# A fused transformer block on one core: a second output bank, six banks on the way into the expert phase, and a reordered way to the first gather

## The chip, the cores and the metric

The kernel runs on one core of one Trainium2 chip. The metric is the device time of one execution in microseconds; the times are medians over several executions. A profiled execution gives the rows.

## The reference

Four stages are fused:

```python
h = tok(x)          # per image: 1024 grid points of a 128x128x64 map, 8 learned sampling points each,
                    # bilinear sampling (4 corners), 8-head attention of each point over its samples
h = concat([h, txt(...)])        # 77 text tokens per image: table lookups, projection, layer norm
h = h + attn(layernorm(h))       # two-layer residual MLP; its weights take one AdamW step on the
                                 # gradient summed over all tokens, then it runs on the queries
h = h + ffn(layernorm(h))        # 6 experts (64-64-64), router 64-32-6, softmax, top 2, weighted sum
```

The sampling of an image is `v00*(1-wx)*(1-wy) + v01*wx*(1-wy) + v10*(1-wx)*wy + v11*wx*wy` at 8192 places, which depend on the image's own features through a small network (matrix, layer norm, gelu, matrix). The gradient needs all tokens before the queries can be processed, so the experts cannot start before the last image is sampled.

## The kernel before

Tokens lie in nine slots of 128x512 floats (eight images and the text). All arithmetic is fp32. The core's engines each run a list of instructions in order and hand over through semaphores.

**The way to the first gather.** SyncE issues four transfers: `w_early` (parameters), `xref` (the four corner values of image 1's reference grid, 1 MB), `txt_i` (text indices) and `w_late`. VectorE clears buffers (L1283 to L1293), makes the text row numbers (L1296), on which GpSimd's ten text gathers wait, centres two parameters (L1302 to L1304), and weighs `xref` into `xrefw` in one 128x2048 operation (`weigh_reference`, L1134). TensorE transposes and sums the four corners (stage `qf`, L745), ScalarE copies the result to `qfT`, and TensorE runs `off1` (first matrix of the sampling network) and `qry` (the queries). `points_round` on VectorE does the layer norm (r = 2), the gelu's parts ("gelu_arg" and 3), and the positions, corners, fractions, the four weights per place and the row numbers (r = 4, L1170 to L1186). `og` and `off2` are the two TensorE stages between. `rows_live` publishes the row numbers, and GpSimd begins.

**The image loop.** Each of eight images has eight chunks of 128 points. For each chunk GpSimd issues eight indirect DMAs (L695), 128 rows of 1 KB each, into one of `RING = 4` places of `gath`, once the chunk that held the place has been weighed (semaphore `weighed`). VectorE multiplies a chunk by its weights in one 128x2048 operation (`weigh`, L1362) into one of two `gathw` buffers; TensorE sums the corners while transposing (`sum_corners`, L873, into `b_smp`); ScalarE copies to `smpT`; TensorE makes keys and values (`keys_values`, L884 and L885), which waits also for the attention of an earlier chunk (`attended`, the write of `h_all` at L1273); VectorE does scores and attention. Between these, the engines run the previous image's MLP forward and backward pass and the next image's way to its row numbers. `AUX` names the stages that take the three `b_aux` banks in turn.

**After the loop.** The last attention, the last image's MLP pass, the sum of gradients and the weight update (`updated`) run one after another. `keep_busy` issues filler matmuls (L831) in TensorE's pauses.

**The expert phase.** `phase23_tensor`, `phase3_scalar` and `phase23_vector` run 31 rounds. The orders `PE_ROUNDS`, `ACT_ROUNDS` and `DVE_ROUNDS` are written out by hand: for round t three lists, worked through at three places of the round; -1 is what comes ahead of round 0. Their entries are (operation, slot): `z1`, `z2` the updated MLP's matmuls, `g1`, `g2` their tanh and copy on ScalarE, `s1`, `k1`, `h1`, `s2`, `h2` VectorE's parts of it; `ce`, `sq`, `uc`, `va`, `ev`, `ns`, `rb`, `u2` the second layer norm (`ns` for a batch of slots, `BATCH`); `rh`, `rc`, `lg`, `la`, `sh`, `ex`, `be`, `se`, `ga`, `we`, `r3`, `rt` the router, from hidden layer to the two shares of each token, which `rt` copies and sends to memory (`rout_out`) and SyncE reads back, spread over 64 partitions, as `shares`. Each TensorE operation of these lists takes `b_aux[0]` or `b_aux[1]` in turn and waits until the operation two places before has been read. Of the expert work, unit t is slot t // 3 with one pair of experts: `l1(t)` in round t into the two banks of `b_kv` (L399), `l2(t, x)` in round t + 1 into `b_v[1]` or `b_smp` (L409), the product with the shares `e2r` on VectorE in round t + 3 (L655), and `l3(t, x)` in round t + 4 (L428). x is the half of the array's rows (64 of 128) that the matmul reads. `eb3(s)` (L416) opens the sum of slot s in the one output bank `b_aux[2]` and waits until VectorE has added the sum of slot s - 1 to `h_of(s - 1)` (L661, `y_done`); the second half of a unit waits for the first (`l3_half`). SyncE stores each finished slot.

```python
def eb3(s):
    after(pe, y_done, s)
    pe.wait_ge(cread("r3"), s + 1)
```

## Time and profile before

| | |
|---|---|
| Median of 3 runs | 908.38 us (908.12 to 915.03) |
| Profiled execution | 903.81 us |
| Its span, first to last instruction | 901.9 us |
| TensorE busy, mean granted clock | 663.7 us (74%), 0.896 |
| VectorE busy | 681.0 us (76%) |
| ScalarE busy | 320.1 us (35%) |
| GpSimd busy | 503.5 us (56%) |
| Chain that ended last, by engine | POOL 54%, issue 19%, PE 17%, DVE 7% |
| First gather of image data issued | 29.52 us |
| Last gathered data landed | 680.65 us |
| First matmul of the expert phase | 726.88 us |

All times are microseconds from the span's start. PE is TensorE, PEld its weight loads, DVE VectorE, ACT ScalarE, POOL GpSimd, SP SyncE. fp32 matmuls and transposes appear as two records each where the operand is passed twice. The granted clock is a share of 2.4 GHz. Busy time is the union of an engine's instructions; register, branch, semaphore and DMA-issuing instructions are not in it, except the indirect DMAs of GpSimd.

### The profile page before, as it was taken

Reading aid. Unit: us, or ns where it says so; the run is one execution under the profiler, and the core shown is the slowest. Engines: PE = TensorE matmul, PEld = TensorE weight load, DVE = VectorE, ACT = ScalarE, POOL = GpSimd, SP = SyncE. Lnnn points to the kernel's source line nnn. Section 1 sums busy time; section 2 is a strip of 40 time slices with the busy share of each in tenths; the row PEclk is TensorE's granted clock in tenths of the full one; section 3 lists DMA queues with packets and bytes.
Section 4 is the critical chain, followed back from the end, with each engine's and each line's share of the span. In section 5 each row is a group of like instructions: output and inputs, shape, how many; then the busy total and the mean of one; then the engine's idle time right before and its main releaser. Section 6 shows DMA issues by size and latency. Waiting matters only on the chain.

```text
span 901.9 us, 12272 instructions
## 1 busy us (share of the span) xinstructions
PE 663.7 (74%) x3867; PEld 480.0 (53%) x3867; DVE 681.0 (76%) x1489; ACT 320.1 (35%) x828; POOL 503.5 (56%) x526
## 2 busy tenths in 40 slices
PE   3276766776667668667676767776678889999997
PEld 3275655556646556665575657556557544333321
DVE  6588878786888779778878878786889577786632
ACT  1143124223322332241343124223322366575662
POOL 4577777777777777777777777777770000000000
PEclk9998789898799988897988786898889999999997
DMA  6243343334333433433343343333330000456463
GB/s 217 64 153 106 102 142 111 105 101 150 105 103 101 151 105 101 149 105 104 103 151 105 99 138 118 105 101 104 105 103 18 0 1 0 100 126 157 117 155 93
DMA packets 32478, 96.38 MB, mean 107 GB/s; under 512 B 9788, under 2 KB 9868, under 8 KB 31176
## 3 DMA queue, kind: packets, MB, share of 16 engines
q0 software_dynamic: 24896, 67.35, 24.8%
q1 hardware_dynamic: 7344, 28.54, 10.9%
q10 hardware_dynamic: 216, 0.22, 0.1%
q8 instruction: 11, 0.18, 0.1%
q14 instruction: 11, 0.09, 0.0%
HBM read 93.49 MB, written 2.58 MB: 107 GB/s over the span
## 4 chain that ended last, share of the span: by engine, by line
POOL 54%; issue 19%; PE 17%; DVE 7%; DMA 1%; ACT 1%; POOLq 1%; SPq 0%; DVEq 0%; ACTq 0%
POOL gath L695 54%; PE b_aux L428 4%; PE b_kv L399 3%; PE b_v L409 2%; PE b_aux L416 1%; PE b_smp L831 1%; PE b_aux L365 1%; PE b_aux L369 1%; PE b_aux L359 1%; DMA gathw<-rout_out 1%; PE b_aux L766 1%; PE b_aux L362 0%; PE b_smp L409 0%; PE b_aux L384 0%; PE b_aux L745 0%
## 5 line engine op out<-in xcount | busy, mean ns | idle before, releaser
L695 POOL DMA_INDIRECT gath<-x_pairs,row x512 | 493.6, 964 | 164.3 <-issue 155.8
L873 PE MATMUL b_smp<-w_early,gathw 128*128 128x128 f32 x1024 | 174.1, 342 | 162.9 <-DVE gathw L1362 162.9
L873 PEld LDWEIGHTS b_smp<-w_early,gathw 128*128 128x128 f32 x1024 | 155.8, 179 | 194.6 <-DVE gathw L1362 151.3
L1362 DVE TENSOR_TENSOR gathw<-gath,b_w 128x2048 f32<-128x2048 f32 x64 | 146.3, 2286 | 117.2 <-DMA gath<-x_pairs,row 116.6
L927 ACT ACTIVATE smpT<-b_smp 128x512 f32<-128x512 f32 x64 | 38.2, 597 | 280.5 <-PE b_smp L873 280.5
L884 PE MATMUL b_kv<-w_early,smpT 128*128 128x128 f32 x512 | 109.7, 298 | 34.8 <-DVE h_all L1273 24.6
L884 PEld LDWEIGHTS b_kv<-w_early,smpT 128*128 128x128 f32 x512 | 83.9, 205 | 50.7 <-ACT smpT L927 49.9
L1267 DVE TENSOR_REDUCE ho<-av 128x64 f32<-128x512 f32 x66 | 64.8, 982 | 0.0
L428 PE MATMUL b_aux<-gath,w_late 64*64 64x512 f32 x216 | 61.3, 645 | 2.1 <-PE b_aux L428 2.0
L885 PE MATMUL b_v<-w_early,smpT 128*128 128x128 f32 x256 | 54.2, 297 | 0.0
L655 DVE TENSOR_TENSOR gath<-gath,gathw 128x512 f32<-128x512 f32 x54 | 35.2, 686 | 25.1 <-PE b_aux L428 22.1
L885 PE MATMUL b_kv<-w_early,smpT 128*128 128x128 f32 x256 | 50.5, 280 | 0.0
L1250 DVE TENSOR_TENSOR qk<-b_kv,qry 128x512 f32<-128x512 f32 x65 | 44.4, 683 | 0.1
L1262 DVE TENSOR_REDUCE score<-qk 128x64 f32<-128x512 f32 x65 | 43.8, 675 | 0.0
L885 PEld LDWEIGHTS b_v<-w_early,smpT 128*128 128x128 f32 x256 | 43.8, 214 | 0.0
L885 PEld LDWEIGHTS b_kv<-w_early,smpT 128*128 128x128 f32 x256 | 39.8, 196 | 0.0
L766 PE MATMUL b_aux<-t_uT,w_late 128*128 128x512 f32 x72 | 36.4, 609 | 0.0
L515 ACT ACTIVATE gath<-b_kv,w_late 128x1024 f32<-128x1024 f32 x27 | 30.1, 1116 | 6.3 <-PE b_kv L399 6.1
L399 PE MATMUL b_kv<-q_all,w_late 64*128 64x512 f32 x108 | 30.5, 641 | 0.0
L409 PE MATMUL b_smp<-gath,w_late 64*64 64x512 f32 x108 | 29.7, 626 | 0.0
L409 PE MATMUL b_v<-gath,w_late 64*64 64x512 f32 x108 | 29.0, 614 | 0.0
L745 PE MATMUL b_aux<-w_early,xrefw 128*128 128x128 f32 x144 | 20.1, 300 | 11.9 <-DVE xrefw L1134 11.9
(304 smaller groups left out, 1176.4 us busy)
## 6 DMA issues: line engine op xcount, KB each, us to landing
gathw<-rout_out SPq DMA_DIRECT2D x54, 256.0 KB, 5.0
xref<-x_ref SPq DMA_DIRECT2D x9, 1024.0 KB, 4.9
gath<-x_pairs,row POOLq DMA_INDIRECT x512, 2.7
tokens_out<-h_all SPq DMA_DIRECT2D x9, 256.0 KB, 2.1
w_late<-late SPq DMA_DIRECT2D x1, 1897.5 KB, 9.7
w_early<-early SPq DMA_DIRECT2D x1, 616.0 KB, 3.6
rout_out<-xref ACTq DMA_DIRECT2D x9, 24.0 KB
txt_cat<-txt_table,txt_row POOLq DMA_INDIRECT x5, 3.2
```

Source lines behind the costliest of these rows:

```text
L399: last = pe.matmul(e1_bank[:, b * COLS:(b + 1) * COLS], par("ew1")[half[b], p * P:(p + 1) * P], q_of(s)[half[b], :], start=True, stop=True)
L409: last = pe.matmul(e2_bank[x][half[k], :], par("ew2")[half[x], p * C:(p + 1) * C], e1[half[x], t % 2, b * COLS:(b + 1) * COLS], start=True ...
L428: last = pe.matmul(y_bank[half[k], :], par("ew3")[half[x], p * P + k * C:p * P + (k + 1) * C], e2r[half[x], t % 2, x ^ k, :], start=False, ...
L695: pool.indirect_dma_start(dst, None, table, bass.IndirectOffsetOnAxis(ap=index.bitcast(U32), axis=0), engine_sem=index_used).then_inc(done ...
L766: return pe.matmul(dst[:, :], w, src[:, :], start=True, stop=True)
L873: last = pe.matmul(b_smp[:, j * 128:(j + 1) * 128], gathw[:, c % 2, k, j * 128:(j + 1) * 128], ident, is_transpose=True, start=(k == 0), s ...
L884: pe.matmul(b_k[:, cols], smpT[:, c % 2, cols], par("wk2"), start=True, stop=True)
L885: last = pe.matmul(b_v[c % 2][:, cols], smpT[:, c % 2, cols], par("wv2"), start=True, stop=True)
L1250: dve.tensor_tensor(qk[:, :].rearrange("p (n c) -> p n c", n=POINTS), b_k[:, :].rearrange("p (n c) -> p n c", n=POINTS), qry[:, c * C:(c + ...
L1262: raw = step(dve.tensor_reduce(sc.rearrange("p n h -> p (n h)"), qk[:, :].rearrange("p (m d) -> p m d", d=DH), AX, ALU.add))
L1267: summed_values = step(dve.tensor_reduce(ho[:, :], av[:, :].rearrange("p (n c) -> p c n", n=POINTS), AX, ALU.add))
L1362: dve.tensor_tensor(gathw[:, c % 2, :, :].rearrange("p k (n c) -> p n k c", n=POINTS), gath[:, c % RING, :, :].rearrange("p n (k c) -> p n ...
```

## The change

- `EARLY` gives `wq2`, `wk2` and `wv2` to `LATE`: `w_early` has 848 columns instead of 1232. `txt_i` is sent first. The query matmuls and their copy come after `off2` and after `w_late` has landed; filler matmuls stand ahead of `qf` (4) and in the old place of `qry` (7).
- VectorE's clearing of buffers is split: part at once, part after `refb`, part after the first row numbers. Fractions and weights ("shares" in `points_round`) come after the row numbers.
- Weighing is done in four pieces of 128x512, for the reference (whose layout changes to pairs first) and for each chunk; TensorE waits for each piece. The last chunk of an image has a semaphore for each pair of gathers.
- Ahead of round 0 the operations of the lists take six banks in turn: `b_aux[0]`, `b_aux[1]`, `b_v[1]`, `b_smp` and both of `b_kv`. The three orders are new; 35 instead of 19 TensorE operations come ahead of round 0.
- The sums of even and odd slots go to two banks, `b_aux[2]` and `b_w`. In the last three units the second halves go to a bank of their own (`y_last`), without a wait for the first halves, and VectorE adds both.

Of the orders only the new lists up to the first rounds are shown.

```diff
-EARLY = [("ident", 128), ("wq2", 128), ("wo1", 2 * HID), ("wo2", 128), ("wk2", 128), ("wv2", 128),
-         ("bo1", 128), ("lng", 128), ("lnb", 128), ("bo2", 128), ("refw", 32), ("refpx", 16)]
-LATE = [("mk", 128), ("mv", 128), ("mlr", 128), ("mq", 128), ("mw1", 128), ("mw2", 128), ("mw2t", 128),
+EARLY = [("ident", 128), ("wo1", 2 * HID), ("wo2", 128), ("bo1", 128), ("lng", 128), ("lnb", 128), ("bo2", 128), ("refw", 32), ("refpx", 16)]
...
-LATE = [("mk", 128), ("mv", 128), ("mlr", 128), ("mq", 128), ("mw1", 128), ("mw2", 128), ("mw2t", 128),
+LATE = [("wq2", 128), ("wk2", 128), ("wv2", 128), ("mk", 128), ("mv", 128), ("mlr", 128), ("mq", 128), ("mw1", 128), ("mw2", 128), ("mw2t", 128),
...
-        e1_bank, e2_bank, y_bank = b_kv, [b_v[1], b_smp], b_aux[2]
+        e1_bank, e2_bank, y_bank = b_kv, [b_v[1], b_smp], [b_aux[2], b_w]
...
+        LAST, y_last = UNITS - EPAIRS, e1_bank[:, 0:COLS]
...
+        PE_ROUNDS = {-1: ([("z1", 0), ("z1", 1), ("z1", 2), ("z1", 3), ("z2", 0), ("z1", 4), ("z1", 5), ("z2", 1), ("z2", 2), ("ce", 0), ("va", 0), ("z2", 3), ("ce", 1), ("z2", 4), ("z2", 5), ("ce", 2), ("va", 1), ("va", 2), ("rb", 0), ("ce", 3), ("z1", 6), ("rh", 0), ("ce", 4), ("lg", 0), ("va", 3), ("z1", 7), ("rb", 1), ("rb", 2), ("z1", 8), ("rh", 1), ("rh", 2), ("va", 4), ("lg", 1), ("ce", 5), ("z2", 6)], [], []),
+                     0: ([], [("va", 5)], []),
+                     1: ([("z2", 7)], [], [("z2", 8), ("r3", 0)]),
+                     2: ([], [("lg", 2)], []),
+                     3: ([("rb", 3), ("rb", 4)], [("rb", 5), ("rh", 3)], []),
...
+        ACT_ROUNDS = {-1: ([("g1", 0), ("g1", 1), ("g1", 2), ("g2", 0), ("g1", 3), ("g1", 4), ("g2", 1), ("g2", 2), ("sq", 0), ("g1", 5), ("g2", 3), ("uc", 0), ("sq", 1)], [], []),
+                      0: ([("uc", 1), ("sq", 2), ("uc", 2), ("g2", 4), ("g2", 5), ("rc", 0), ("sq", 3), ("uc", 3), ("g1", 6), ("sq", 4), ("uc", 4), ("g1", 7), ("rc", 1), ("rc", 2), ("g1", 8), ("ex", 0), ("sq", 5), ("uc", 5), ("g2", 6)], [("g2", 7)], []),
+                      1: ([("ga", 0)], [], [("g2", 8), ("rt", 0)]),
...
+        DVE_ROUNDS = {-1: ([("s1", 0), ("k1", 0), ("s1", 1), ("h1", 0), ("h1", 1), ("s1", 2), ("s2", 0), ("k1", 1), ("s1", 3), ("k1", 2), ("h2", 0), ("h1", 2), ("s1", 4), ("k1", 3), ("s2", 1), ("h2", 1), ("s2", 2), ("s1", 5), ("k1", 4), ("h1", 3), ("k1", 5), ("ev", 0), ("h2", 2)], [], []),
+                      0: ([], [("ns", 0), ("s2", 3), ("h1", 4), ("h2", 3), ("u2", 0), ("ev", 1), ("s2", 4), ("ev", 2)], []),
+                      1: ([], [], [("h2", 4), ("ns", 1), ("ev", 3), ("h1", 5), ("la", 0), ("u2", 1), ("u2", 2), ("s2", 5), ("h2", 5), ("s1", 6), ("sh", 0), ("k1", 6), ("s1", 7), ("s1", 8), ("k1", 7), ("be", 0), ("se", 0), ("k1", 8), ("ev", 4), ("ev", 5), ("we", 0), ("ns", 2), ("la", 1)]),
+                      2: ([], [], [("la", 2), ("sh", 1), ("u2", 3), ("h1", 6), ("u2", 4), ("be", 1)]),
...
-        cbank = {x: b_aux[k % 2] for k, x in enumerate(CAUX)}
+        EMPTY = [b_aux[0], b_aux[1], b_v[1], b_smp, b_kv[:, 0:COLS], b_kv[:, COLS:2 * COLS]]
+        LEAD = len(PE_ROUNDS[-1][0])
+        place = {x: k % len(EMPTY) if k < LEAD else k % 2 for k, x in enumerate(CAUX)}
+        cbank = {x: EMPTY[place[x]] for x in CAUX}
+
+        def last_in(k, ops):
+
+            same = [x for x in ops if place[x] == k]
+            return same[-1] if same else None
...
+            def wait_read(op):
+                if op is not None:
+                    pe.wait_ge(u2_done if op[0] == "rb" else cread(op[0]), op[1] + 1)
+
             def c1(name, s):
 
                 n = s + 1
                 at = CAUX.index((name, s))
-                if at >= 2:
-                    before, sb_ = CAUX[at - 2]
-                    pe.wait_ge(u2_done if before == "rb" else cread(before), sb_ + 1)
+                wait_read(last_in(place[(name, s)], CAUX[:at]))
                 dst = cbank[(name, s)]
...
+                if t == 0:
+                    wait_read(last_in(4, CAUX[:LEAD]))
+                    wait_read(last_in(5, CAUX[:LEAD]))
...
             def eb3(s):
-                after(pe, y_done, s)
+                after(pe, y_done, s - 1)
                 pe.wait_ge(cread("r3"), s + 1)
-                pe.matmul(y_bank[:, :], par("eb3", ROUT), routT[:, s % GROUP, :], start=True, stop=False,
+                pe.matmul(y_bank[s % 2][:, :], par("eb3", ROUT), routT[:, s % GROUP, :], start=True, stop=False,
                           skip_group_check=True).then_inc(sem("eb3_made"), 1)
 
             def l3(t, x):
-                p = t % EPAIRS
+                s, p = t // EPAIRS, t % EPAIRS
                 if x == 0:
                     for y in range(2):
                         pe.wait_ge(e2r_done[y], t + 1)
-                    after(pe, l3_made, t)
+                    after(pe, l3_made, min(t, LAST))
+                elif t < LAST:
+                    pe.wait_ge(l3_half, t + 1)
                 else:
-                    pe.wait_ge(l3_half, t + 1)
+                    pe.wait_ge(e1_done, UNITS)
+                dst = y_last if x == 1 and t >= LAST else y_bank[s % 2]
                 for k in range(2):
-                    last = pe.matmul(y_bank[half[k], :], par("ew3")[half[x], p * P + k * C:p * P + (k + 1) * C],
-                                     e2r[half[x], t % 2, x ^ k, :], start=False,
+                    last = pe.matmul(dst[half[k], :], par("ew3")[half[x], p * P + k * C:p * P + (k + 1) * C],
+                                     e2r[half[x], t % 2, x ^ k, :], start=(x == 1 and t == LAST),
                                      stop=(x == 1 and p == EPAIRS - 1), skip_group_check=True)
                 last.then_inc(l3_half if x == 0 else l3_made, 1)
...
+            def l3_over(n):
+                after(dve, l3_made, n)
+                if n > LAST:
+                    dve.wait_ge(l3_half, n)
...
-                        after(dve, l3_made, u - 1)
+                        l3_over(u - 1)
...
-                    dve.wait_ge(l3_made, EPAIRS * (s + 1))
-                    dve.tensor_tensor(h_of(s), h_of(s), y_bank[:, :], ALU.add).then_inc(y_done, 1)
+                    l3_over(EPAIRS * (s + 1))
+                    if s == SLOTS - 1:
+                        link(dve.tensor_tensor(h_of(s), h_of(s), y_last, ALU.add))
+                    dve.tensor_tensor(h_of(s), h_of(s), y_bank[s % 2][:, :], ALU.add).then_inc(y_done, 1)
...
+            sp.dma_start(txt_i[:, :], txt_idx).then_inc(txt_in, 16)
             sp.dma_start(w_early[:, :], early).then_inc(params_in, 16)
-            sp.dma_start(xref[:, :, :, :].rearrange("p k n c -> p (k n c)"), x_ref[0]).then_inc(ref_in, 16)
-            sp.dma_start(txt_i[:, :], txt_idx).then_inc(txt_in, 16)
+            sp.dma_start(xref[:, :, :, :, :].rearrange("p j k n c -> p (j k n c)"), x_ref[0]).then_inc(ref_in, 16)
             sp.dma_start(w_late[:, :], late).then_inc(late_in, 16)
...
-                    pool.wait_ge(weighed, i * CHUNKS + (PRIME + c - RING + 1))
+                    pool.wait_ge(weighed, i * (PAIRS * CHUNKS) + (2 * PRIME + PAIRS * (c - RING + 1)))
...
+                        done = gathered_last[n // 2] if c == CHUNKS - 1 else gathered[c % RING]
+                        gather(gath[:, c % RING, n, :], x_pairs, row[:, k:k + 1], done, used)
...
-                    pe.wait_ge(ref_used, now("ref"))
                     for j in range(PAIRS):
+                        pe.wait_ge(ref_weighed, now("weighed") + j)
                         for k in range(4):
                             last = pe.matmul(dst[:, j * 128:(j + 1) * 128],
-                                             xrefw[:, k, 2 * j:2 * j + 2, :].rearrange("p a c -> p (a c)"),
+                                             xrefw[:, j, k, :, :].rearrange("p a c -> p (a c)"),
                                              ident, is_transpose=True, start=(k == 0), stop=(k == 3))
...
+                    pe.matmul(b_smp[:, 0:256], ident, w_early[:, lng_at:lng_at + 256], start=True, stop=True)
 
 
             pe.wait_ge(params_in, 16)
             first = lambda name: PRIME + 1
+            keep_busy(4)
             for name in AUX_Q:
+                if name == "qry":
+                    keep_busy(7)
+                    continue
                 points_stage(name, AUX_Q, first, None)
             pe.wait_ge(late_in, 16)
+            points_stage("qry", AUX_Q, first, None)
...
-                    pe.wait_ge(weighed, i * CHUNKS + (PRIME + c + 1))
                     pe.wait_ge(smp_copied, i * CHUNKS + (PRIME + c))
                     for j in range(PAIRS):
+                        pe.wait_ge(weighed, i * (PAIRS * CHUNKS) + (2 * PRIME + PAIRS * c + j + 1))
                         for k in range(4):
                             last = pe.matmul(b_smp[:, j * 128:(j + 1) * 128],
                                              gathw[:, c % 2, k, j * 128:(j + 1) * 128], ident,
...
-                dve.tensor_tensor(xrefw[:, :, :, :].rearrange("p k n c -> p (k n) c"),
-                                  xref[:, :, :, :].rearrange("p k n c -> p (k n) c"),
-                                  bc(refw, C), ALU.mult).then_inc(ref_used, 1)
+                for j in range(PAIRS):
+                    dve.tensor_tensor(xrefw[:, j, :, :, :], xref[:, j, :, :, :],
+                                              bc(refw.rearrange("p (k n) -> p k n", k=4)[:, :, 2 * j:2 * j + 2], C),
+                                              ALU.mult).then_inc(ref_weighed, 1)
...
+                    step(dve.scalar_tensor_tensor(row_next[:, :], corner[:, :, 1], float(W), corner[:, :, 0],
+                                                  ALU.mult, ALU.add))
+                if r == "shares":
...
-            step(dve.memset(grad[:, :], 0.0))
             step(dve.memset(bias_sums[:, :], 0.0))
-
-            for name in ("k1t", "dz2t", "dz1t", "dz2", "dz1", "u"):
+            step(dve.memset(var[:, :, :], 1.0))
+            for name in ("k1t", "dz2t", "dz1t"):
                 step(dve.memset(T[name][:, :], 0.0))
-            for tile in (b_k, b_v[0], b_v[1], qry, h_all[:, 1, :]):
-                step(dve.memset(tile[:, :], 0.0))
-            step(dve.memset(prob[:, :, :, :], 1.0))
-            step(dve.memset(var[:, :, :], 1.0))
             dve.wait_ge(txt_in, 16)
             sync()
             dve.scalar_tensor_tensor(txt_row[:, :], txt_i[:, 0:TXT_CHUNKS], float(TXT_ROWS),
                                      txt_i[:, TXT_CHUNKS:2 * TXT_CHUNKS], ALU.mult, ALU.add).then_inc(rows_txt, 1)
+            step(dve.memset(grad[:, :], 0.0))
...
+            for tile in (T["dz2"], T["dz1"], T["u"], b_k, b_v[0], b_v[1]):
+                step(dve.memset(tile[:, :], 0.0))
...
+            points_round("shares", first, None)
             dve.wait_ge(rows_b, PRIME + 1)
...
+            for tile in (qry, h_all[:, 1, :]):
+                step(dve.memset(tile[:, :], 0.0))
+            step(dve.memset(prob[:, :, :, :], 1.0))
...
-                    if c < RING:
+                    if c == RING - 1:
+                        dve.wait_ge(gathered[c], i * (16 * POINTS) + 16 * POINTS)
+                    elif c < RING:
                         dve.wait_ge(gathered[c], i * (2 * 16 * POINTS) + 16 * POINTS)
-                    else:
+                    elif c < CHUNKS - 1:
                         dve.wait_ge(gathered[c % RING], i * (2 * 16 * POINTS) + 2 * 16 * POINTS)
                     dve.wait_ge(summed, i * CHUNKS + (PRIME + c - 1))
-                    dve.tensor_tensor(gathw[:, c % 2, :, :].rearrange("p k (n c) -> p n k c", n=POINTS),
-                                      gath[:, c % RING, :, :].rearrange("p n (k c) -> p n k c", k=4),
-                                      bc(wts[:, c, :].rearrange("p (n k) -> p n k", k=4), C), ALU.mult
-                                      ).then_inc(weighed, 1)
+                    for j in range(PAIRS):
+                        if c == CHUNKS - 1:
+                            dve.wait_ge(gathered_last[j], i * (2 * 16) + 2 * 16)
+                        two = slice(2 * j, 2 * j + 2)
+                        dve.tensor_tensor(gathw[:, c % 2, :, j * 128:(j + 1) * 128].rearrange("p k (n c) -> p n k c", n=2),
+                                          gath[:, c % RING, two, :].rearrange("p n (k c) -> p n k c", k=4),
+                                          bc(wts[:, c, j * 8:j * 8 + 8].rearrange("p (n k) -> p n k", k=4), C), ALU.mult
+                                          ).then_inc(weighed, 1)
...
                     if r == 4:
+                        points_round("shares", now, None)
```

## Rows read from the trace of the kernel before

**Rows 1.** The page, costliest groups: busy, mean ns, idle before, releaser.

```profile
L695 POOL DMA_INDIRECT gath<-x_pairs,row x512 | 493.6, 964 | 164.3 <-issue 155.8
```

**Rows 2.** One image: PE, PEld, DVE, ACT, POOL busy; clock, DMA share, GB/s.

```profile
343.00:424.00 81.00, 56.86 (x355) 48.60 (x354) 64.31 (x131) 24.91 (x79) 61.53 (x64) 0.88 0.38 117
```

**Rows 3.** Timeline to the first gather: start, duration, engine, line, tiles.

```profile
4.57 1.02 DVE L1291 MEMSET b_kv<- 128x512 f32 x2
...
9.51 2.29 DVE L1134 TENSOR_TENSOR xrefw<-xref,b_w 128x2048 f32<-128x2048 f32 x1
...
11.94 3.65 PE L745 MATMUL b_aux<-w_early,xrefw 128*128 128x128 f32 x16 [11.94 <-DVE xrefw L1134]
...
18.29 0.29 DVE L1144 TENSOR_TENSOR oh<-b_aux,w_early 128x128 f32<-128x128 f32 x1 [5.82 <-PE b_aux L738]
...
24.27 0.45 PE L758 MATMUL b_aux<-w_early,oh 128*128 128x128 f32 x1 [4.15 <-DVE oh L1163]
...
27.09 0.29 DVE L1179 TENSOR_TENSOR frac<-px,corner 128x128 f32<-128x128 f32 x1
...
28.13 0.21 DVE L1186 SCALAR_TENSOR_TENSOR row_next<-corner 128x64 f32<-128x64 f32 x1
...
29.52 0.95 POOL L695 DMA_INDIRECT gath<-x_pairs,row  x1 [8.54 <-DVE row L1192]
```

**Rows 4.** Two DMA issues, w_early then xref: time from issue to landing.

```profile
DMA to landing us min/median/max: 3.6/3.6/3.6
...
L672 SPq DMA_DIRECT2D xref<-x_ref x1: 408/408/408, 1.2 to 1.2; - x1
...
DMA to landing us min/median/max: 6.0/6.0/6.0
```

**Rows 5.** Timeline at the end of the loop, around the last weighing.

```profile
680.68 2.29 DVE L1362 TENSOR_TENSOR gathw<-gath,b_w 128x2048 f32<-128x2048 f32 x1
...
682.88 0.68 DVE L1250 TENSOR_TENSOR qk<-b_kv,qry 128x512 f32<-128x512 f32 x1
...
683.02 1.97 PE L873 MATMUL b_smp<-w_early,gathw 128*128 128x128 f32 x16 [1.02 <-DVE gathw L1362]
683.48 0.26 DVE L1255 TENSOR_REDUCE ha<-prob 128x8 f32<-128x64 f32 x1
...
686.45 0.46 PE L884 MATMUL b_kv<-w_early,smpT 128*128 128x128 f32 x2 [1.03 <-DVE h_all L1273]
```

**Rows 6.** Busy time in stretches of the expert phase, columns as in rows 2.

```profile
729.40:773.90 44.50, 40.66 (x148) 16.36 (x148) 37.50 (x107) 31.33 (x54) 0.00 (x0) 0.92 0.08 21
726.90:777.10 50.20, 45.83 (x166) 18.67 (x166) 40.27 (x113) 34.91 (x60) 0.00 (x0) 0.93 0.14 33
781.50:785.50 4.00, 4.00 (x26) 1.07 (x24) 3.62 (x14) 2.83 (x5) 0.00 (x0) 1.00 0.03 6
893.00:894.00 1.00, 1.00 (x4) 0.00 (x0) 0.00 (x0) 0.00 (x0) 0.00 (x0) 0.50 0.00 0
```

**Rows 7.** VectorE's waits from 729.4 to 774: total us, times, longest.

```profile
DVE lg L579 <- PE b_aux L384: 1.5, 1, 1.5
DVE top L615 <- ACT pe_ L492: 1.5, 1, 1.5
```

**Rows 8.** Timeline of TensorE at the first third-layer matmuls.

```profile
777.09 0.65 PE L428 MATMUL b_aux<-gath,w_late 64*64 64x512 f32 x2
777.10 0.65 PE L409 MATMUL b_smp<-gath,w_late 64*64 64x512 f32 x2
```

**Rows 9.** TensorE's waits from 726.8 us to the end.

```profile
PE b_aux L416 <- DVE h_all L661: 2.2, 4, 0.8
```

**Rows 10.** Timeline of the tail.

```profile
887.48 1.12 PE L416 MATMUL b_aux<-xref,w_late 12*128 12x512 f32 x2 [0.79 <-DVE h_all L661]
...
894.71 4.00 PE L428 MATMUL b_aux<-gath,w_late 64*64 64x512 f32 x8 [0.16 <-PE b_aux L428]
...
898.76 0.69 DVE L661 TENSOR_TENSOR h_all<-h_all,b_aux 128x512 f32<-128x512 f32 x1 [6.57 <-PE b_aux L428]
```

101 lines of the change are left out of this document (50 added, 51 removed), and 30 rows, old and new, of tables (DVE_ROUNDS, PE_ROUNDS).

## The prediction

> **What bounds the kernel now.** I read the page first, then the image loop in windows, then the timeline of the two ends. The page's costliest group is GpSimd's gather: 512 of them at 964 ns, with 155.8 us of issue gaps, about 0.30 us each [rows 1]. That is 1.27 us a gather and 649 us of the span's 901.9, and the group's other idle time (8.5 us) lies ahead of the first one: once begun, GpSimd waits for nobody. In 81 us of the loop, one image, VectorE is busy 64.3 us and TensorE 56.9 [rows 2], so both have room. The kernel is therefore three pieces end to end: the way to the first gather, 29.52 us [rows 3]; 512 gathers, which no edit here shortens; and from the last landing (680.65) to the end, 221 us, in which first VectorE's chain and then TensorE set the pace. An edit is worth what it takes out of the first and the third piece.
>
> **The way to the first gather.** Before, VectorE begins weighing the reference rows at 9.51, after seventeen memsets and the parameter work, though the rows were issued at 1.22 and landed 6.0 us later, at 7.2 [rows 3, 4]. The change takes 192 KB out of the transfer ahead (w_early landed 3.6 us after its issue at 0.75 [rows 4]) and puts txt_i in front of it, one issue of 0.46 us: these about cancel, so parameters land at 4.4 and reference rows at 7.2. VectorE's parameter work (1.9 us, the stretch that ended at 9.5) is over at 6.3, so the weighing starts at 7.2, 2.3 us earlier. It is now four slices at 0.60 each (priced below), done at 7.85 to 9.65.
> TensorE took 3.65 us for the 16 transposes of the reference here, and 1.97 for the same 16 transposes late in the loop [rows 3, 5]: on the way in it runs at half pace, although the windows give a granted clock of 1.00 there, so I go by the durations. The four new filler matmuls are 8 passes of 256 columns; from transposes of 128 columns at 0.21 to 0.23 a pass I estimate 0.43 a pass, 3.4 us, from 4.4 to 7.8, just as the first slice comes. At half pace the transposes then end at 11.5 instead of 15.6. From there to VectorE's read of the hidden layer it was 18.29 - 15.60 = 2.7 us [rows 3], so 14.2. But VectorE has new work ahead of that read: after the last slice 0.8 for refb, and six memsets that come later than before, at 0.51 to 0.54 each (two of 128x512 took 1.02 [rows 3]), 3.2 in all: it is free at 13.7, so these are just covered, by 0.5 us. If TensorE were at full pace it would be VectorE that is late and 13.7 would stand. Gain at this point 4.1 (half pace) to 4.6.
> The seven fillers behind off1 replace the query's matmuls and take 14 passes, 6.0 us at half pace. TensorE's next step came 24.27 - 18.29 = 5.98 us after VectorE's read [rows 3], so they fit with nothing to spare; I allow a loss of 0.3. At the end, the four operations from 27.09 to 28.13 that make the weights now stand behind the row numbers: 1.04 less on the path [rows 3]. The query matmuls, their copy and the moved memsets (some 1.2 us) now lie ahead of the first weighing of a gathered chunk. That may come 2 us later relative to the gathers, and costs nothing, because the ring holds four chunks, 40 us of gathers, and the text gathers, ten at 1.25, are over by about 17. Sum: 4.1 + 1.04, plus 0.3 for a clock that rises part-way, minus 0.1: 5.4; bounds 4.2 and 6.6. The first gather starts at about 24.1.
> On this the Trainium skill ("TensorE: Matmul & The Clock Gate", Part 1) says that the array starts at half rate and that sustained work releases it. By that the fillers would lift the clock before the transposes, and the end of this piece would come at 6.0 instead of 5.4; the rows show TensorE at half pace through its work up to 20.1 with a gap of 0.75 us in it, which neither proves nor refutes it for an unbroken run.
>
> **The loop.** 64 weighings become 256 slices and 8 of the reference become 32. A 128x2048 weighing takes 2.20 us to the start of the next operation, a 128x512 one 0.60 [rows 5]: four slices cost 0.2 more; by durations (2.29 against four of 0.68) it is 0.43. VectorE has 16.7 us free per image [rows 2], so up to 3.9 us more per image is covered. GpSimd's wait for the ring is the same in other units. Gain and loss 0.
> At the end of the loop that cover is gone. VectorE goes straight from image 8's seventh chunk to the last weighing at 680.68, as the data land (680.65), so the finer waits on the last chunk find nothing to start early. TensorE can begin at the first slice, but what the next keys and values wait for is VectorE's h_all: at 686.45 TensorE had sat idle 1.03 us for it [rows 5]. So the slices only cost: two weighings, 0.4 (0.2 to 0.9). 
>
> **The expert phase's way in.** Before, TensorE alternates two banks and waits for readers. I looked at who is behind. From 729.4 to 773.9 VectorE is busy 37.5 of 44.5 us, and its gaps are mostly links of its own short chains; its true waits come to 4.1, of which 3.0 are the two shown [rows 6, 7]. So VectorE bounds this stretch, and six banks can at best remove those 4.1. In the new order VectorE has more ahead of the first expert product: s1, k1 of slots 7 and 8, h1 6 and u2 of 3 and 4 (seven operations at 0.66), two ev (0.4), the normalisation of batch 2 (4.0: from 781.5 to 785.5 [rows 6]), less one se (1.9): 7.1 more. The first product moves from 773.9 to 773.9 - 4.1 + 7.1 = 776.9, and the first third-layer matmul from 777.09 [rows 8] to 778.3. By then TensorE has done z2 of 6 to 8 (2.9), va 5 (1.0), three rb (1.4) and rh 3 (0.5) that used to come later: 5.7. Net 5.7 - 1.2 = 4.5 if no VectorE wait is left, 0.4 if all stay. TensorE's clock was 0.93 over 726.9 to 777.1 [rows 6], 3.5 us lost; falls may come again, but with VectorE the bound TensorE has some 4 us to hide them. I take 3.0, since new hand-overs will leave a third of the waits. Behind it TensorE is busy nearly all the time, so work done earlier comes off the end.
>
> **Two output banks.** eb3 of a slot waited for the addition of the slot before: 2.2 us in four waits, 0.8 of them the last one [rows 9]; the second bank removes this. 1.2 for the first three (0.5 to 1.4).
> At the tail, eb3 starts at 887.48 after that 0.79 wait, and then six halves run one after another, since both halves of a unit add into one bank; a unit took 4.00 us at half clock (granted 0.50 at 893) [rows 6, 10]. Elsewhere third-layer and second-layer matmuls, which read the two row halves of the array and write two banks, start within 0.01 us of each other and both run 0.65 [rows 8]. Now the second halves of the last three units go to y_last. New tail: eb3 886.7 to 887.8; unit 24 both halves at once until 888.9; unit 25, whose product is ready at 888.6, until 890.1; VectorE's last product pair from 889.0 to 890.3; unit 26 until 891.5; then two additions instead of one, linked, 0.7 each: 892.9, against 898.76 + 0.69 = 899.45: 6.5. The clock's fall came at about 891.3; if it comes before unit 26 is over, or one unit still runs serially, 1 to 2 are lost. I take 6.0 (4.0 to 6.6).
>
> **Sum.** 5.4 - 0.4 + 3.0 + 1.2 + 6.0 = 15.2 us against the profiled execution's 903.81 (span 901.9), which gives 888.6. The median of the runs shown is 908.38, 4.6 above it, without a row that says why; the same subtraction from it gives 893.2, and this I predict. About 1%, 9 us, is what a measurement of this kernel can tell from no change.
>
> **The rivals.**
> (a) The way in is VectorE's, and all its waits stay: the third term is 0.4, the time 895.8. For it: 37.5 of 44.5 busy. Against: the two largest waits are for TensorE and ScalarE results that the new order puts further ahead. 0.17.
> (b) Fillers lift TensorE's clock on the way in: the first term 6.0 to 6.6, so 892.3. Against it: half pace up to 20.1. 0.15.
> (c) Separate banks don't make the last halves run together, because both come from one instruction stream in which a product arrives late: the tail yields only the wait and part of the clock, 2.0, the time 897.2. Against: rows 8. 0.12. That the freed banks do nothing at all would be (a) and (c) together, about 899.8.
> (d) Slower: the slices make VectorE the loop's bound, and the ring runs full. Place: rounds 0 to 7 of each image, where GpSimd would wait for weighed. 36 slices an image stand against 16.7 us of room, so it decides from 0.46 us of extra cost per slice, and to be 1% slower (24 us over eight images, 3.0 each) it takes 0.55. The nearest rows say 0.05 to 0.11. Time 918. 0.04.
> (e) Smaller losses add up, each term at its low end (4.2 - 0.9 + 0.4 + 0.5 + 4.0 = 8.2): 900.2. 0.08.
> My forecast has 0.44.
>
> **How the numbers follow.** Below 899.3 lie the forecast, (a), (b) and most of (c): 0.86. Within 1%: (e) and the rest of (c), 0.10. Slower: 0.04. The range reaches from all high ends (6.6 - 0.2 + 4.5 + 1.4 + 6.6 = 18.9, so 889.5, with 2 us off for the 4.6 us between profile and median) to (e): 887.5 to 900.5.
>
> **What would show it.** The first gather at 24 instead of 29.5; GpSimd's group in the loop unchanged at 1.27 us a gather and without a wait for VectorE; the stretch from the last landing to the weights' update 0.4 longer; the first third-layer matmul about 51.5 us after the first z1 (50.2 before) with more done; no wait of eb3 for h_all; in the tail halves starting in pairs and some 4 us from eb3 to the last matmul instead of 11.3. The prediction is wrong if any GpSimd wait for VectorE appears in the loop, if VectorE's new memsets delay the hidden layer, or if TensorE idles before the first product for shares that are late.

## The result and the profile after

The changed kernel takes 895.37 us (median of 4 runs, 893.45 to 896.8) against 908.25 for the kernel before on the same chip (4 runs); the ratio is 0.988, with a 95% interval of 0.983 to 0.993, so the gain is clear of none and small. Some executions of the program fall into a slower state, and the ratios here leave those out, so they need not be the quotient of the medians. The profiled execution has a span of 892.7 us against 901.9. The 9.2 us between the spans divide like this:

| stretch | before | after | gain | forecast |
|---|---|---|---|---|
| start to first gather | 29.52 | 23.70 | 5.8 | 5.4 |
| first to last gather's start | 648.07 | 642.53 | 5.5 | 0 |
| last gather's start to first z1 | 49.29 | 50.18 | -0.9 | -0.4 |
| first z1 to the end of the span | 175.0 | 176.3 | -1.3 | 10.2 |

The median came within 3 us of the forecast, but these lines add up to some 9 us of the 15.2 forecast. The profiled execution, 894.84 us, is 6.2 above the 888.6 that the prediction gave for it. The two medians lie 12.9 us apart, the two profiled executions 9.0, and no row accounts for the difference. Two of the four lines were wrong: the loop gave what I had not seen, and the expert phase gave back less than nothing.

**The start.** Timeline to the first gather, start, duration, engine and line (compare [rows 3]):

```profile
7.58 2.48 DVE L1173 TENSOR_TENSOR xrefw<-xref,b_w 128x512 f32<-128x512 f32 x4 [0.69 <-DMA xref<-x_ref]
8.68 3.15 PE L774 MATMUL b_aux<-w_early,xrefw 128*128 128x128 f32 x16
...
12.58 1.08 PE L767 MATMUL b_aux<-w_early,qfT 128*128 128x32 f32 x8 [0.75 <-ACT qfT L965]
13.61 0.48 DVE L1354 MEMSET b_v<- 128x512 f32 x1
14.01 0.27 DVE L1183 TENSOR_TENSOR oh<-b_aux,w_early 128x128 f32<-128x128 f32 x1
...
22.56 0.39 DVE L1234 TENSOR_SCALAR row<-row_next,row_base 128x32 int32<-128x32 f32 x2
...
23.70 1.05 POOL L723 DMA_INDIRECT gath<-x_pairs,row  x1 [7.58 <-DVE row L1234]
```

The transposes L774 run beside the weighing L1173 instead of behind it, the hidden layer is in its bank by about 13.6, and VectorE, still at its memsets, reads it at 14.01. So VectorE is the later of the two, by some 0.3 us, where the prediction had its memsets just covered.

**The loop.** On the page, the group of the gathers (compare [rows 1]):

```profile
L723 POOL DMA_INDIRECT gath<-x_pairs,row x512 | 487.8, 953 | 163.3 <-issue 155.4
```

The time between gathers is the same, but the mean gather is 953 ns instead of 964, and 512 times 11 ns is 5.6 us: all of the gain. One by one, nearly all gathers take 0.94 to 0.96 us in both traces. In before 21 take over 1.1 us, in after 5; over 0.97 us it is 38 and 28.

**The expert phase.** Busy time in stretches from the first z1 to the end, columns PE, PEld, DVE, ACT, POOL, then TensorE's granted clock, DMA share and GB/s (compare [rows 6]):

```profile
732.00:748.00 16.00, 14.79 (x66) 8.14 (x68) 13.46 (x41) 9.59 (x19) 0.00 (x0) 0.89 0.00 1
748.00:755.00 7.00, 5.04 (x26) 2.38 (x22) 6.44 (x19) 5.11 (x11) 0.00 (x0) 1.00 0.01 4
755.00:771.00 16.00, 10.87 (x24) 3.96 (x25) 6.89 (x30) 4.48 (x7) 0.00 (x0) 0.51 0.00 0
771.00:781.00 10.00, 10.00 (x47) 3.68 (x47) 4.45 (x14) 6.66 (x10) 0.00 (x0) 0.93 0.46 115
781.00:890.00 109.00, 105.43 (x640) 33.34 (x636) 69.24 (x164) 66.58 (x96) 0.00 (x0) 1.00 0.58 142
```

From 755 to 771 no engine works much. TensorE is at 0.51, its level of 1.2 GHz, and even so has idle time. The timeline of TensorE, ScalarE and VectorE there shows one chain, each link with what released it:

```profile
749.75 0.27 PE L395 MATMUL b_v<-w_late,rhT 128*128 128x24 f32 x1
...
752.64 0.20 DVE L635 TENSOR_REDUCE top<-pe_ 128x8 f32<-128x48 f32 x1
...
756.68 0.16 DVE L589 TENSOR_SCALAR cvar<-b_aux 128x8 f32<-128x8 f32 x1
756.89 1.87 PE L380 MATMUL b_aux<-w_late,t_sq 128*128 128x2 f32 x8 [2.41 <-DVE cvar L589]
758.62 2.05 PE L373 MATMUL b_aux<-q_all,nw 128*128 128x512 f32 x2
760.71 0.69 ACT L485 ACTIVATE t_sg<-b_aux,hnb 128x512 f32<-128x512 f32 x1 [5.08 <-PE b_aux L373]
761.87 0.21 ACT L514 ACTIVATE top<-top 128x8 f32<-128x8 f32 x1
762.11 0.17 DVE L646 TENSOR_SCALAR top<-top 128x8 f32<-128x8 f32 x1 [3.15 <-ACT top L514]
...
767.48 0.20 DVE L599 TENSOR_TENSOR lg<-b_v,w_late 128x48 f32<-128x48 f32 x1
767.82 1.97 PE L425 MATMUL b_v<-gath,w_late 64*64 64x512 f32 x4 [3.24 <-DVE lg L599]
...
771.59 0.99 PE L401 MATMUL b_aux<-w_early,rout 128*12 128x128 f32 x4
...
781.06 1.29 DVE L680 TENSOR_TENSOR gath<-gath,gathw 128x512 f32<-128x512 f32 x2
```

VectorE goes through the routing (be 0 and se 0, from 752.64) and k1 8 before ev 4 (756.68) empties the bank that va 5 (L380) needs. z2 7 (L373) stands behind va 5, and g2 7 (ACT L485) waits for z2 7. ga 0 (L514) stands behind g2 7, and we 0 (L646) waits for ga 0. Behind we 0 and ns 2 stands la 1 (L599, 767.48), which reads b_v, filled at 749.75, and until then l2 of round 0 can't write that bank. r3 0 (L401) stands behind it in TensorE's queue, although its input was ready at 763.5. So slot 0's shares start 8 us late, and the first expert product comes 64.65 us after the first z1, instead of 47.0 before and some 50 forecast. What follows is shorter, 111.6 us to the end against 128.0: more was done ahead, and the tail took 5.6 us less.

**The tail** did its part (compare [rows 10]):

```profile
883.83 1.12 PE L432 MATMUL b_aux<-xref,w_late 12*128 12x512 f32 x2
...
884.88 0.65 PE L447 MATMUL b_aux<-gath,w_late 64*64 64x512 f32 x2
...
884.89 0.65 PE L447 MATMUL b_kv<-gath,w_late 64*64 64x512 f32 x2
...
888.12 0.60 PE L447 MATMUL b_kv<-gath,w_late 64*64 64x512 f32 x2
888.81 0.69 DVE L687 TENSOR_TENSOR h_all<-h_all,b_kv 128x512 f32<-128x512 f32 x1 [1.28 <-PE b_kv L447]
889.53 0.69 DVE L688 TENSOR_TENSOR h_all<-h_all,b_aux 128x512 f32<-128x512 f32 x1
```

The halves start in pairs, 0.01 to 0.04 us apart, and eb3 to the last addition's end takes 6.4 us instead of 12.0. Part of this is the clock: in before TensorE was at 0.50 from 891.3 on, so 7.4 us of that tail ran at half rate, which is 3.7 us of its work; in after all of the tail's matmuls ran at full rate. The wait of eb3 for h_all is gone as well. In before four of the nine eb3 stood idle for it, 2.2 us in all [rows 9]; in after none has idle time ahead of it, and the last one starts at 883.83, as the matmuls before it end.

### The profile page after: what moved, and what is told of

It reads as the page before. It is cut to its first block, busy times and chain, and to the rows that moved or that the text cites. A ratio compares the mean times of both kernels' runs of the same rounds, so it can differ in the third digit from the quotient of the medians.

```text
span 892.7 us, 12783 instructions
## 1 busy us (share of the span) xinstructions
PE 675.9 (76%) x3889; PEld 479.9 (54%) x3889; DVE 693.3 (78%) x1709; ACT 321.7 (36%) x828; POOL 497.6 (56%) x526
## 4 chain that ended last, share of the span: by engine, by line
POOL 51%; issue 18%; PE 18%; DVE 10%; ACT 1%; DMA 1%; POOLq 1%; SPq 0%; DVEq 0%; ACTq 0%
POOL gath L723 51%; PE b_v L425 3%; PE b_kv L413 3%; PE b_aux L447 2%; PE b_w L447 1%; DVE gathw L1412 1%; PE b_smp L862 1%; DMA xref<-x_ref 1%; PE b_aux L380 1%; PE b_aux L432 1%; PE b_aux L376 1%; PE b_smp L425 1%; DVE q_all L581 1%; PE b_aux L401 1%; PE b_aux L795 1%
## 5 line engine op out<-in xcount | busy, mean ns | idle before, releaser
L723 POOL DMA_INDIRECT gath<-x_pairs,row x512 | 487.8, 953 | 163.3 <-issue 155.4
L1412 DVE TENSOR_TENSOR gathw<-gath,b_w 128x512 f32<-128x512 f32 x256 | 158.7, 682 | 98.8 <-DMA gath<-x_pairs,row 98.3
L911 PE MATMUL b_smp<-w_early,gathw 128*128 128x128 f32 x1024 | 165.9, 316 | 78.9 <-DVE gathw L1412 78.9
L911 PEld LDWEIGHTS b_smp<-w_early,gathw 128*128 128x128 f32 x1024 | 133.9, 161 | 123.3 <-DVE gathw L1412 114.8
L922 PE MATMUL b_kv<-w_late,smpT 128*128 128x128 f32 x512 | 119.4, 320 | 101.4 <-DVE h_all L1315 100.7
L922 PEld LDWEIGHTS b_kv<-w_late,smpT 128*128 128x128 f32 x512 | 91.7, 224 | 119.2 <-issue 104.9
L923 PE MATMUL b_v<-w_late,smpT 128*128 128x128 f32 x256 | 60.6, 326 | 0.0
L1099 ACT ACTIVATE prob<-score 128x64 f32<-128x64 f32 x64 | 16.4, 256 | 108.1 <-DVE score L1320 106.4
L923 PE MATMUL b_kv<-w_late,smpT 128*128 128x128 f32 x256 | 54.2, 297 | 0.0
L923 PEld LDWEIGHTS b_v<-w_late,smpT 128*128 128x128 f32 x256 | 49.7, 241 | 0.0
L923 PEld LDWEIGHTS b_kv<-w_late,smpT 128*128 128x128 f32 x256 | 43.3, 212 | 0.0
L447 PE MATMUL b_aux<-gath,w_late 64*64 64x512 f32 x108 | 29.0, 613 | 1.5 <-PE b_aux L447 0.8
```

The lines of the kernel that those rows point to most:

```text
L447: last = pe.matmul(dst[half[k], :], par("ew3")[half[x], p * P + k * C:p * P + (k + 1) * C], e2r[half[x], t % 2, x ^ k, :], start=(x == 1 a ...
L723: pool.indirect_dma_start(dst, None, table, bass.IndirectOffsetOnAxis(ap=index.bitcast(U32), axis=0), engine_sem=index_used).then_inc(done ...
L911: last = pe.matmul(b_smp[:, j * 128:(j + 1) * 128], gathw[:, c % 2, k, j * 128:(j + 1) * 128], ident, is_transpose=True, start=(k == 0), s ...
L922: pe.matmul(b_k[:, cols], smpT[:, c % 2, cols], par("wk2"), start=True, stop=True)
L923: last = pe.matmul(b_v[c % 2][:, cols], smpT[:, c % 2, cols], par("wv2"), start=True, stop=True)
L1412: dve.tensor_tensor(gathw[:, c % 2, :, j * 128:(j + 1) * 128].rearrange("p k (n c) -> p n k c", n=2), gath[:, c % RING, two, :].rearrange( ...
```

## The experiments

The marks of every profile, in us. "Long" counts gathers over 1.1 us. "Clock" is what TensorE lost to a granted clock below 1.00 between the first z1 and the last addition: each window's length (8 us, the last one shorter) times one minus its clock, summed. Only where TensorE is the bound is all of that time lost to the kernel. In the stall of after it is not: of the 17.1 us at half rate from 755.31 on TensorE worked in 12.2, so its own work got at most 6.1 us longer there, where the column counts 8.5.

| kernel | first gather | loop | long | last gather to z1 | z1 to product | z1 to end | clock | median |
|---|---|---|---|---|---|---|---|---|
| before | 29.52 | 648.07 | 21 | 49.29 | 47.03 | 175.0 | 7.4 | 908.25 |
| after | 23.70 | 642.53 | 5 | 50.18 | 64.65 | 176.3 | 10.3 | 895.37 |
| e1 old orders, two banks | 23.40 | 640.45 | 1 | 52.78 | 47.22 | 167.1 | 3.4 | 886.91 |
| e2 reads first | 23.79 | 641.53 | 3 | 50.59 | 56.58 | 168.0 | 6.9 | 888.21 |
| e3 whole weighing | 24.35 | 646.26 | 16 | 50.91 | 63.83 | 175.3 | 10.2 | 898.64 |
| e4 before + tail and banks | 28.42 | 646.42 | 20 | 49.32 | 47.35 | 170.4 | 6.9 | 898.06 |
| e5 e2 + fillers | 23.93 | 644.53 | 7 | 52.65 | 52.68 | 165.8 | 1.7 | 885.97 |
| e6 before + pieces | 29.52 | 641.74 | 4 | 49.69 | 47.79 | 178.8 | 11.2 | 900.88 |
| e7 e3 + memset | 23.38 | 643.91 | 8 | 49.61 | 63.43 | 175.2 | 10.2 | 894.38 |
| e8 no start fillers | 24.20 | 643.34 | 5 | 51.23 | 63.52 | 176.7 | 11.9 | 897.81 |
| e9 old orders, six banks | 23.48 | 641.66 | 3 | 50.95 | 47.39 | 170.6 | 8.6 | 886.05 |
| e10 la 1 alone | 23.71 | 640.58 | 2 | 50.94 | 60.50 | 171.7 | 8.6 | 891.30 |
| e11 after, again | 23.79 | 641.52 | 3 | 50.84 | 64.83 | 177.8 | 12.0 | 893.58 |

The runs were made on several chips, so each median is to be compared with before's on its chip: 908.25 for after, 906.87 for e1 to e4, 904.56 for e5 to e8, 906.19 for e9 to e11. The marks vary without an edit that touches them: with the same code the first gather comes at 28.42 to 29.52 in before, e4 and e6, and at 23.38 to 24.35 in the nine others that keep the new start whole; the loop takes 640.45 to 644.53 us in the nine kernels with pieces.

### The orders

**e1.** The changed kernel with the old orders and two banks:

```diff
-        PE_ROUNDS, ACT_ROUNDS, DVE_ROUNDS of after
+        PE_ROUNDS, ACT_ROUNDS, DVE_ROUNDS of before
-        EMPTY = [b_aux[0], b_aux[1], b_v[1], b_smp, b_kv[:, 0:COLS], b_kv[:, COLS:2 * COLS]]
+        EMPTY = [b_aux[0], b_aux[1]]
```

> The changed kernel with the orders of the kernel before on TensorE, ScalarE and VectorE and with two banks on the way in; everything else stays. Theory (the new orders themselves made the stall: TensorE waits for reads that stand behind the routing in VectorE's list, VectorE waits for ScalarE, ScalarE for TensorE): the first product comes about 47 to 49 us after the first z1, as in the kernel before, instead of 64.65, TensorE keeps full clock there, first z1 to the end of the span takes 166 to 169 us instead of 176.3, and the time is 884 to 889. Rival (the six banks and the new orders still save more than the stall costs, since work is done ahead in it): 895 to 900. Second rival (TensorE's clock falls there with any order): first product later than 55 us after the first z1.

Measured: 886.91 us, ratio to before 0.979 (0.973 to 0.985), the first product at 47.22, 167.1 to the end. The theory holds on each number. In the 16 us before the first product TensorE works nearly without a gap, at the full 2.4 GHz:

```profile
748.00:764.00 16.00, 15.10 (x76) 6.79 (x72) 13.67 (x51) 11.83 (x22) 0.00 (x0) 1.00 0.26 61
```

So new orders and six banks together cost 9.2 us behind the first z1. The clock column differs by 6.9 (10.3 against 3.4); half of TensorE's busy time at half rate differs by 4.3 (7.7 against 3.4). How the 9.2 divide between clock and waiting is therefore known only roughly.

**e2.** After, with two reads moved ahead of the routing in VectorE's list:

```diff
-  ... ("k1", 7), ("be", 0), ("se", 0), ("k1", 8), ("ev", 4), ("ev", 5), ("we", 0), ("ns", 2), ("la", 1)]
+  ... ("k1", 7), ("ev", 4), ("la", 1), ("be", 0), ("se", 0), ("k1", 8), ("ev", 5), ("we", 0), ("ns", 2)]
```

> The changed kernel with one line of VectorE's order changed: ev 4 and la 1, which TensorE waits for, stand ahead of be 0, se 0, we 0 and ns 2 instead of among and behind them. Theory (a chain of the order): l2 of round 0 starts by about 758 of the changed kernel's time instead of 767.8, r3 0 by 760 instead of 771.6, the first product comes 52 to 55 us after the first z1 instead of 64.65, the time is 884 to 890. Rival (the clock, whatever the order): TensorE is at half rate between 30 and 50 us after the first z1 as now, and no more than 3 us come back (892 to 896). Rival (VectorE's work bounds the stretch anyway): no more than 3 us either, with VectorE busy throughout.

Measured: 888.21 us, ratio 0.980 (0.974 to 0.985), 168.0 from z1 to the end. The same links in e2's timeline:

```profile
750.90 0.20 DVE L599 TENSOR_TENSOR lg<-b_v,w_late 128x48 f32<-128x48 f32 x1
...
752.60 1.05 PE L380 MATMUL b_aux<-w_late,t_sq 128*128 128x2 f32 x8
...
758.99 1.97 PE L425 MATMUL b_v<-gath,w_late 64*64 64x512 f32 x4
...
762.76 1.06 PE L401 MATMUL b_aux<-w_early,rout 128*12 128x128 f32 x4
...
772.49 0.69 DVE L680 TENSOR_TENSOR gath<-gath,gathw 128x512 f32<-128x512 f32 x1
```

Two entries of a list give back 8.3 of the 9.2 us. l2 of round 0 (758.99) and r3 0 (762.76) are 9 us earlier, each a little later than I wrote, and the product at 56.58 misses my 52 to 55. The reason is in the durations: 1.97 and 1.06 are half pace. TensorE fell to half rate there again, from 754 to 764, though from 751.54 on it works without a gap. The clock rival, which gave back no more than 3 us, is refuted as the cause of the 8 us and stands as a cost beside it.

**e10.** Only la 1 is moved:

```diff
+  ... ("k1", 7), ("la", 1), ("be", 0), ("se", 0), ("k1", 8), ("ev", 4), ("ev", 5), ("we", 0), ("ns", 2)]
```

> The changed kernel with la 1 alone moved ahead of be 0; ev 4 stays behind the routing. It splits the gain of 8 us that both moves gave on the way to the first product. If ev 4 is the first link (va 5, z2 7, g2 7, ga 0, we 0 follow each other from it) and la 1 the second (it holds l2 of round 0 and r3 0 behind it): the first product comes 59 to 62 us after the first z1, between 56.6 with both and 64.65 with neither. If la 1 alone makes the stall: 56 to 58. If ev 4 alone: 63.5 to 65.

Measured: the product at 60.50, 171.7 to the end, 891.30 us. Each link is worth about 4 us (64.65, 60.50, 56.58), as the chain has it.

**e9.** Old orders with six banks (e1 without its second edit).

> The changed kernel with the three orders of the kernel before, but with the six banks for the operations ahead of round 0. Against the run with those orders and two banks it tells what the banks alone are worth. Theory of the prediction (TensorE's waits for the two banks are the loss that six banks end): the first product 43.5 to 46 us after the first z1 instead of 47.2. Rival (VectorE's and ScalarE's work sets the pace, TensorE only waits elsewhere): 46.5 to 47.5, and 165 to 168 us from the first z1 to the end, as with two. Both expect 883 to 889.

Measured: the product at 47.39, against 47.22 with two banks; 886.05 us. Less the clock, z1 to the end is 162.0 against 163.7. The rival holds for the way in: taking TensorE's bank waits away does not bring the product any earlier. The waits move: between the first z1 and the product TensorE waits 0.2 us for ScalarE's results instead of 2.4, and 4.8 for VectorE's instead of 1.6. The 170.6 is above the rival's 165 to 168; the clock column has 5.2 us more than in e1.

**e5.** e2 with matmuls into the unused bank b_aux[2] where TensorE idled for over 1 us:

```diff
+                fill({("z2", 1): 5, ("va", 0): 4}.get((name, s), 0))
...
                 if t == 0:
+                    fill(6)
                     wait_read(last_in(4, CAUX[:LEAD]))
```

> The kernel with ev 4 and la 1 early, and matmuls into an unused bank at the three places on the way to the first product where TensorE had stood idle for over 1 us (5 ahead of z2 1, 4 ahead of va 0, 6 ahead of l1 of round 0); they leave the results alone. With the order mended, TensorE still ran at half rate for some 9 us about 38 to 48 us after the first z1, which is 4.5 to 5 us of its work. Theory (the rate falls after idle time): no half rate there, first product 51 to 53 us after the first z1 instead of 56.6, first z1 to the end 163 to 165 us instead of 168.0, time 882 to 885. Rival (the rate falls there whatever TensorE does, or the fillers take the time that they save): 167 us or more, and no change in the time.

The stretch that ran at 0.50 in e2, and the one before it:

```profile
737.00:753.00 16.00, 14.84 (x80) 8.90 (x79) 14.82 (x44) 11.57 (x23) 0.00 (x0) 1.00 0.01 2
753.00:769.00 16.00, 16.00 (x69) 7.17 (x69) 11.62 (x47) 11.04 (x19) 0.00 (x0) 1.00 0.01 2
```

No half rate is left ahead of the product, which comes at 52.68, as expected: 3.9 us earlier, for 6.8 us of clock, so that up to 2.9 went to the fillers' own work. But z1 to the end is 165.8, above my 163 to 165: behind the product TensorE fell to half rate once, at 807, where e2 did not, and lost the 1.7 us in the table. At 885.97 us (0.978, 0.974 to 0.982) it has the lowest median of all, though e1 and e9 are within what can be told apart.

**e11.** The changed kernel once more, with no edit.

> The changed kernel as it is, once more beside the others on one chip, for what varies by itself: first to last gather 640 to 645 us with fewer than 9 gathers over 1.1 us, first product 63 to 65.5 us after the first z1 with TensorE at half rate before it, 175 to 177 us from the first z1 to the end, time 893 to 897, which is 6 to 10 us above the run with six banks and the old orders.

Measured: 893.58 us (0.989, 0.986 to 0.992), product at 64.83, all within the ranges but z1 to the end, 177.8, which is 0.8 above its range, with 1.7 us more of clock than in after. The stall is the kernel's, not one execution's. e9, on the same chip, is 7.5 us below it (0.981, 0.978 to 0.984): the old orders are the better ones, and here the intervals do not overlap.

### The loop

**e3.** After, with whole weighing in the loop: one instruction of 128x2048 with then_inc(weighed, PAIRS) in place of the four of L1412.

> The changed kernel with the gathered corners weighed in one instruction per chunk again; the reference, the start and the expert phase stay. If the pieces made the loop 5.5 us shorter: first to last gather back to about 648 us from 642.5, the gathers over 1.1 us long at their old places, and the time 899 to 901. If the pieces have no part in that and its length varies by itself or comes from the start: 641 to 645 and 894 to 897. The stretch from VectorE's last landing to the first z1 gets shorter by 0.2 to 0.5 us with whole weighing by either.

**e6.** Before, with the pieces alone:

```diff
-                    dve.tensor_tensor(gathw[:, c % 2, :, :] ... ).then_inc(weighed, 1)
+                    for j in range(PAIRS):
+                        two = slice(2 * j, 2 * j + 2)
+                        last = dve.tensor_tensor(gathw[:, c % 2, :, j * 128:(j + 1) * 128] ... )
+                    last.then_inc(weighed, 1)
```

> The kernel before with the weighing of a gathered chunk in four instructions instead of one, its semaphore raised by the last of them alone, so that TensorE gains nothing by it. Theory (the pieces take 0.2 us longer on VectorE, so that a gather no longer starts just inside an instruction of VectorE that reads two tiles of SBUF, and is not held by it): gathers of over 1.1 us fall from 21 to fewer than 8, first to last gather 640 to 643.5 us instead of 648.07, time about 4 us below that of the kernel before. Rival (the shorter loop comes from the new start or from the earlier sums): 646 to 648.5, 15 or more long gathers.

The page's gather group in e3:

```profile
L723 POOL DMA_INDIRECT gath<-x_pairs,row x512 | 492.0, 961 | 163.9 <-issue 155.7
```

and in e6:

```profile
L695 POOL DMA_INDIRECT gath<-x_pairs,row x512 | 487.0, 951 | 164.2 <-issue 155.7
```

e3: 16 long gathers, loop 646.26, 898.64 us. e6: 4 long gathers, loop 641.74, 900.88 us against 904.56 (0.994, 0.990 to 0.998). Put in, the pieces shorten the loop by 6.3 us; taken out, they lengthen it by 3.7. The start and the earlier sums are not needed for it: e6 has neither. The other number that I gave for e3, a shorter way from the loop to z1, can't be read: it is 50.91 against 50.18, with TensorE's clock below 1.00 in both; e6 against before (below) is the clean pair.

Why, one sees where a long gather stands. Timeline of after, GpSimd and VectorE, at the same operations of two images:

```profile
343.88 0.69 DVE L1267 SCALAR_TENSOR_TENSOR t_d<-t_s,t_sg 128x512 f32<-128x512 f32 x1
344.40 0.99 POOL L723 DMA_INDIRECT gath<-x_pairs,row  x1 [0.30 <-issue]
344.49 0.69 DVE L1269 TENSOR_TENSOR t_res<-t_res,t_s 128x512 f32<-128x512 f32 x1
...
424.58 0.69 DVE L1269 TENSOR_TENSOR t_res<-t_res,t_s 128x512 f32<-128x512 f32 x1
424.65 1.44 POOL L723 DMA_INDIRECT gath<-x_pairs,row  x1 [0.30 <-issue]
425.18 0.69 DVE L1271 SCALAR_TENSOR_TENSOR t_dp<-t_lr,w_late 128x512 f32<-128x512 f32 x1
```

At 344.40 the gather starts 0.09 us before an instruction of VectorE (and 0.17 us before the end of the one ahead), at 424.65 it starts 0.07 us into the same one, and takes 0.45 us more. The rule holds to the hundredth: in before, after, e3, e6 and e7, behind the first image, every gather over 0.97 us starts inside a VectorE instruction that reads two operands from SBUF, and takes 0.82 us plus what is then left of that instruction (0.82 + 0.62 = 1.44 at 424.65, and 0.82 + 0.17 = 0.99 at 344.40), within 0.01 us or two. None of the many gathers that start inside a weighing, qk or av, which read one operand from a bank, or inside a reduction, is held. The order matters too: a gather that starts in the first 0.04 us or so of such an instruction is mostly not held, and of the over 200 gathers in the thirteen profiles during whose first 0.7 us one of 128x512 begins none takes over 0.95. No run moves an operand of a holding instruction into a bank, which would test this directly. With the excess over 0.947 us of all gathers above 0.97 summed, image 1 included, this makes 8.5 us in before and 3.3 in after, and the loop less this excess is 638.4 to 639.9 us in all thirteen profiles: hardly anything else varies in it.

Four pieces take 2.48 us where the whole took 2.29, so VectorE's instructions behind them stand 0.2 us later against the gathers. One of the longest holds, a gather inside t_res (L1269 of after), comes in 8 of 8 images in before and 7 in e3, and in 2 in after and in e6.

The Trainium skill has half of this ("SBUF — State Buffer", section "Who interferes with whom"): a VectorE instruction with two SBUF inputs contends with a GpSimd instruction that reads SBUF, and issue order decides who blocks. The rows at 344.40 and 424.65 agree: at 424.65 the instruction that came first holds the gather, at 344.40 the one that came 0.09 us later does not. The same section infers that tensor_tensor leaves descriptor generation alone. That it holds no gather already under way fits this, but an indirect gather's start is held.

**e7.** e3, with 0.2 us of idle work behind each weighing:

```diff
+                    dve.memset(key[:, :, :], 0.0)
```

> The changed kernel with whole weighing, as in the second run of this study, and one VectorE memset of 128x144 behind each weighing, about 0.2 us that writes a tile nobody uses in the loop. If only the place in time of VectorE's instructions against the gathers counts, this extra work makes the loop shorter: fewer than 8 gathers over 1.1 us instead of 16, first to last gather 640 to 643.5 us instead of 646.26. If it is the pieces as such (shorter holds of the memory, or TensorE's earlier sums), it stays at 645.5 to 648.

Measured: 8 long gathers and 643.91 us, each just beyond the range that I gave, in the direction of the theory: more work on VectorE made the loop 2.4 us shorter, and the hold inside t_res came in 4 images instead of 7. The hold itself is shown gather by gather. That pieces shorten the loop by moving VectorE's instructions in time is what e3, e6 and e7 agree on, but e7 alone is weak: its 643.91 is one profile, inside the range of the nine kernels with pieces (640.45 to 644.53) and 2.4 us below the lowest of the three with whole weighing and no memset (646.26 in e3, 646.42 in e4, 648.07 in before). That the pieces act by nothing else is not shown.

### The start and the tail

**e8.** After, without the fillers on the way to the first gather:

```diff
-            keep_busy(4)
...
-                    keep_busy(7)
```

> The changed kernel without the 4 and 7 matmuls that keep TensorE busy on the way to the first gather. Theory (VectorE bounds that stretch until the hidden layer is read): the first gather stays at 23.4 to 24.3 us. Rival (the fillers lift TensorE's clock early and that moves the gather): the matmuls behind the reference run at half rate for longer and the first gather comes at 24.8 to 26. The time stays within 2 us of the changed kernel either way.

Measured: the first gather at 24.20, inside the theory's range and 0.5 us later than in after. The transposes take 3.64 instead of 3.15 us, but the hidden layer is read at 14.10 instead of 14.01: in all ten kernels with the new start it is read 6.4 us after the weighing began, whether the transposes took 2.4 or 3.6, so VectorE bounds this stretch. The other 0.4 us come behind it, where og and off2 take 0.45 and 0.76 instead of 0.30 and 0.46. Two kernels that have the fillers show the same two durations and the first gather at 24.35 (e3) and 23.79 (e11), so no gain by the fillers is shown here, and not the 1 to 2 us of the rival. The loop and the stall stay; the median is 897.81 (0.991, 0.988 to 0.994), 2.4 us above after's, on another chip, where I allowed 2.

**e4.** Before, with two output banks and the new tail alone:

```diff
-        e1_bank, e2_bank, y_bank = b_kv, [b_v[1], b_smp], b_aux[2]
+        e1_bank, e2_bank, y_bank = b_kv, [b_v[1], b_smp], [b_aux[2], b_w]
+        LAST, y_last = UNITS - EPAIRS, e1_bank[:, 0:COLS]
...
             def eb3(s):
-                after(pe, y_done, s)
+                after(pe, y_done, s - 1)
...
+                dst = y_last if x == 1 and t >= LAST else y_bank[s % 2]
...
```

> The kernel before with two output banks and the freer end alone, with its own orders, start and whole weighing. Theory (the terms of the prediction for the banks and the tail hold by themselves, 1.2 and 6.0): first z1 to the end of the span 167 to 169 us instead of 175.0, time 7 to 8 us below that of the kernel before on the same chip. Rival (the tail gains only together with the new orders): less than 4 us. The loop from first to last gather stays at 648 us if its length is the kernel's, and comes out differently if it varies by itself.

Measured: z1 to the end 170.4 instead of 175.0, a gain of 4.6 where I expected 6 to 8 and the rival less than 4. Over the whole stretch the clock is nearly the same, 6.9 us against 7.4, but it was lost in other places. From eb3 of the last slot to the end of the last addition it takes 6.4 us instead of 12.0, a gain of 5.6, of which 3.7 is the half rate that before ran into there (in e6 TensorE fell to half rate at 884.8, near the start of the old tail, which takes 13.8 us there). From the first z1 to that eb3 it takes 161.6 instead of 160.6, with 6.8 us of clock against 3.4: less the clock 154.7 against 157.2, a gain of 2.5, about the 2.2 us of eb3's waits, which are gone here too. The median, 898.06, is 8.8 below before's; by the ratio (0.992, 0.988 to 0.997) it is 7. In the profile 1.6 of the gain is loop and 1.1 start, where nothing was changed.

## Why the prediction was right, and where it was wrong

The time was right, 895.37 against 893.2 with 887.5 to 900.5. That is partly luck: of five terms four held in size, one failed by some 12 us, a gain of 5.5 us that had no term stood against it, and the medians lie 3.9 us further apart than the profiled executions. From those alone 9.0 us came of the 15.2.

- **Way to the first gather, 5.4.** 5.8. The gain up to the read of the hidden layer is 4.3 (18.29 to 14.01), as summed, but the prediction let TensorE at half pace come last (14.2) and the memsets be covered by 0.5. The memsets came last, which it had named as a sign of being wrong; it cost 0.3 us. Behind the read the gain is 1.5: the 1.04 of the weights, and TensorE at full pace in og and off2, which not every kernel with this start shows. The sum as written (4.1 + 1.04 + 0.3 - 0.1) makes 5.3, and it takes off 0.1 for the fillers behind off1 where 0.3 had been allowed.
- **The loop, 0.** 5.5. "GpSimd's group in the loop unchanged at 1.27 us a gather" failed. I had taken its mean of 964 ns as a property of the gather, and the row hides 38 gathers that are held. Rival (d) looked at the right pair of engines for the wrong effect. One wait for VectorE did appear, another sign of being wrong, but its 0.3 us are no longer than the gap ahead of any other gather.
- **End of the loop, -0.4.** 49.3 to 49.7 between before and e6, both at clock 1.00: 0.4. The other 0.5 in after goes with a clock of 0.97 in its 50 us.
- **The way in, 3.0.** This is the step that failed, at the sentence "since new hand-overs will leave a third of the waits". With "VectorE bounds this stretch" I added up VectorE's work and counted waits of before, and did not follow the new lists entry by entry. They hold a chain of waits over three engines, in which VectorE stands idle for 13.7 us (2.0, 3.1 and 8.6). e1 against after prices new orders and banks at -9.2 us, e2 and e10 name the two links, and e9 shows that the six banks remove no wait that mattered. In this rival (a) was nearer than the forecast, though it too expected a small gain. The last sentence of the prediction ("TensorE idles before the first product for shares that are late") names what happened; it had no chance of its own, and should have had one.
- **Two output banks, 1.2.** Right as far as it can be seen: eb3's idle time for h_all, 1.4 us ahead of the first three that waited and 0.8 ahead of the last, is gone in every kernel with two banks. In e4, less the clock, the way to the last eb3 is 2.5 us shorter.
- **Tail, 6.0.** 5.6 by its own stretch. The rival (c) is out: pairs start 0.01 to 0.04 us apart. The half rate of [rows 6] ahead of the last matmul came in before and in e6, and in none of the eleven kernels with the new tail. It makes 3.7 of the 5.6; the forecast had counted on being through before it.
- **Rival (b), fillers and the clock.** Not shown: without them the first gather comes at 24.20, within the 23.38 to 24.35 with them. The clock cost more in the stall, which (b) did not look at: between 4.3 and 6.9 us by the two ways of counting it.

## What to carry to other kernels

Before handing TensorE more banks or work ahead, follow each in-order list and ask of every read that frees a bank what stands in front of it: two small reads behind a routing step cost 8 us here, and moving them ahead of it gave them back. A mean over 512 instructions is not a duration; look at its tail, and against what of a neighbouring engine the long ones begin. When the total comes out as forecast, compare stretch by stretch all the same: here a term that missed by 12 us and an unforeseen gain of 5.5 were hidden in it.

## What was unexpected in the hardware

- A gather takes 0.95 us, but 0.82 plus the rest of a VectorE instruction with both inputs in SBUF (0.69 us for 128x512) if it starts inside one, but for its first 0.04 us or so; up to 1.47. Edits that put VectorE's instructions some 0.2 us later changed the loop by 2.4, 3.7 and 6.3 us.
- TensorE's clock falls to half also when it has just worked: in e2 from 754 on, after 1.44 us idle before 751.54; in e4 from 772.7 and again from 813.6, and in e9 from 802.7, after 8 us in which it was busy throughout. Between profiles with the same code from the first z1 on, the loss was 7.4 and 11.2 us (before, e6) and 10.2 to 12.0 (after, e3, e7, e8, e11), and in the first pair it is the whole difference: they differ by 3.8 us there, and by 0.0 once the clock is taken off. The same code is also at half or at full pace at the start, og in 0.45 or 0.30 us.
